# Another order of the same stages, with fewer changes between whole-array and small-tile products on TensorE

## The diff under test

The entries of SCHEDULE are put in another order; there are 864 of them before and after, and they are the same entries. Each engine issues the same instructions with the same waits, in another order. Counted over TensorE's stream, it goes between the whole array and small tiles 72 times instead of 86.

```diff
--- before.py
+++ after.py
@@ -222,65 +222,65 @@
 SCHEDULE = """
-1clear 0clear 0ctx_turn 0stats_ctx 0aggr_ctx 0square_ctx 1restof0 0stats_x 0power_ctx 0norm_keep 0restof0 0aggr_x
-0ctx_norm 0restof0 0square_x 0norm_turn 0power_x 1restof0 0norm 0dve_take 0ctx_keep 0turn 0k 0act_take 0consts 0q0
-0k_keep0 1stats_ctx 0v 0q_keep0 1aggr_ctx 0k_keep1 1square_ctx 0q1 0v_keep 1power_ctx 1ctx_turn 1stats_x 0q_keep1
-0mask0 1ctx_keep 1ctx_norm 0score0 0late_consts 1norm_keep 1norm_turn 0score1 0max0 1k 1aggr_x 0clamp0 1square_x 0max1
-1power_x 1mask_turn 1v 0max2 1mask_keep 0exp0 1norm 1turn 1v_keep 0clamp1 1k_keep0 1act_take 0flip0 0exp1 1dve_take
-1k_keep1 1q0 0max3 1q1 0first0 0clamp2 0total0 0flip1 1q_keep0 1q_keep1 0values0 0total1 0exp2 1mask0 1score0 0denom0
-0clamp3 0inv_denom0 0exp3 1score1 0total2 0spread0 0flip2 1max0 0first1 0flip3 0total3 0first2 0values1 1clamp0
-0first3 0denom1 0spin0 0inv_denom1 0values2 1max1 0spin_keep0 0spread1 0values3 1exp0 0spin1 1max2 0v 0settle0
-0spin_keep1 1clamp1 1clamp2 1max3 1exp1 0k 0settle1 1clamp3 1total0 0out 1exp2 1total1 1flip0 1exp3 0sum 1flip1
-0stats_post 1total2 1flip2 1first0 1first1 1denom0 1flip3 1inv_denom0 1total3 1spread0 1first2 1values0 0k_keep0
-1first3 1values1 1denom1 1spin0 1values2 1inv_denom1 0aggr_post 1spin_keep0 1spread1 1values3 0square_post 1settle0
-0power_post 1spin1 0v_keep 1v 1spin_keep1 1settle1 0k_keep1 1out 0post 0turn 1sum 1k 0act_take 0dve_take 0q_keep0
-1stats_post 1aggr_post 0q0 1square_post 0q1 1power_post 0mask1 0q_keep1 0mask3 1post 0mask0 1v_keep 0mask2 0score0
-1k_keep0 1k_keep1 1turn 0score1 1act_take 1dve_take 1bias 0max0 1q_keep0 1q0 0bias 0max1 1q1 1mask1 0clamp0 1q_keep1
-0max2 1mask3 0exp0 1mask0 1mask2 0clamp1 1score0 0clamp2 0max3 0exp1 1score1 1max0 0flip0 1max1 0exp2 0flip1 0clamp3
-0evac0 0exp3 0flip2 1clamp0 0evac1 0values0 0evac2 1exp0 0values1 0flip3 1clamp1 1max2 1exp1 0values2 0evac3 1flip0
-1max3 0values3 0lift0 1flip1 1clamp2 0lift1 1evac0 1exp2 0back0 1evac1 0back1 1values0 1clamp3 0denom0 1values1
-0denom1 1exp3 0inv_denom0 0inv_denom1 1flip2 0share0 0share1 0attend 1lift0 1evac2 1flip3 0att_keep 0out 1evac3
-1values2 0sum 1values3 0stats_post 1back0 1lift1 0aggr_post 1denom0 1back1 0gain 0restof2 1denom1 1inv_denom0
-0power_post 1inv_denom1 1share0 1share1 0post 1attend 0restof2 0stats_next 1att_keep 1out 0aggr_next 0power_next 0norm
-1sum 0turn 1restof2 1stats_post 0act_take 0bias 1restof2 1aggr_post 0dve_take 1power_post 0k 1gain 1post 0q0 0k_round
-1stats_next 0q1 0q_keep0 0k_part 0v 1aggr_next 0q_keep1 1power_next 1norm 0v_round 0q_widen0 0k_spread 1turn 0q_widen1
-0v_keep 1act_take 1dve_take 0score0 1bias 0score1 0max0 1q0 1k 1q_keep0 0clamp0 0max1 0exp0 1q1 0max2 1v 0clamp1 0max3
-1k_round 1q_widen0 0invert0 1v_round 0clamp2 1q_keep1 0exp1 1v_keep 1q_widen1 1k_part 0clamp3 0scale0 0weigh0
-1k_spread 0invert1 0exp2 0scale1 1score0 0round0 1score1 1max0 0weigh1 0flip0 1max1 0churn1of2 0exp3 0invert2 0round1
-0churn1of2 0scale2 1clamp0 0churn1of2 1max2 0weigh2 0churn1of2 0evac0 0flip1 1exp0 0invert3 0round2 0values0 0press3
-0flip2 1clamp1 0round3 1exp1 1invert0 0evac1 0flip3 1scale0 0evac2 0values1 1weigh0 0evac3 0values2 1max3 0values3 0v
-1invert1 1clamp2 1scale1 1exp2 0average 1weigh1 0out 1round0 1round1 0v_round 1invert2 1clamp3 1scale2 1exp3 1flip0
-1weigh2 0sum 0stats_next 0k 0aggr_next 1evac0 0power_next 0k_round 0norm 1round2 0turn 0v_keep 1flip1 0act_take
-0dve_take 0bias 0k_spread 1evac1 0q0 1invert3 0k_part 0q1 1press3 0q_keep0 0q_keep1 0q_widen0 0q_widen1 1round3
-0score0 0score1 1flip2 0max0 1flip3 0clamp0 1values0 1evac2 1values1 0exp0 1evac3 1values2 0max1 1values3 1v 0max2
-0clamp1 0invert0 0clamp2 0exp1 0scale0 1average 0weigh0 0max3 1out 0round0 0churn0of3 0exp2 0churn0of3 0invert1
-0clamp3 0flip0 0scale1 1sum 0weigh1 1k 1stats_next 1aggr_next 1power_next 0exp3 0invert2 0round1 0scale2 1norm 0flip1
-0evac0 0weigh2 1turn 0evac1 0values0 1act_take 0invert3 1dve_take 1k_round 1q0 1v_round 0press3 1k_spread 1q1 1q_keep0
-0round2 0values1 0round3 1q_keep1 0flip2 1q_widen0 1v_keep 0flip3 0evac2 0evac3 0values2 1k_part 0values3 1q_widen1
-0average 1score0 1score1 1max0 0out 0v 0sum 1clamp0 0stats_next 1exp0 0k 0aggr_next 1max1 0power_next 0norm 1clamp1
-0turn 0act_take 0dve_take 0bias 1max2 1exp1 0gate0 1bias 1max3 0k_keep0 1clamp2 0v_keep 1exp2 0gate1 0k_keep1 1invert0
-1invert1 1scale0 1weigh0 1invert2 0up0 1clamp3 1round0 1scale1 1weigh1 0gelu0 0up1 0gelu1 1round1 0mix0 1scale2 0mix1
-1weigh2 1flip0 0mix2 0down0 1evac0 1exp3 0mix3 1round2 0down1 1invert3 1press3 1round3 1flip1 0ff_sum 1flip2 1evac1
-1flip3 0stats_next 1values0 1evac2 1values1 0aggr_next 1evac3 1values2 0power_next 1values3 1v 0norm 1average 0turn
-1out 0act_take 0dve_take 1v_keep 0q0 1sum 0q1 0q_keep0 1stats_next 1k 0q_keep1 1aggr_next 1power_next 0score0 1norm
-1k_keep0 1turn 0score1 1act_take 1dve_take 1bias 1k_keep1 1gate0 0max0 0max1 0exp0 0max2 1gate1 0exp1 0max3 0exp2 1up0
-1gelu0 1up1 1mix0 1gelu1 1mix1 1down0 1mix2 0total0 1mix3 0exp3 1down1 0total1 0total2 0total3 0flip0 1ff_sum 0flip1
-1stats_next 0first0 1aggr_next 0values0 0first1 1power_next 0flip2 1norm 0inv_denom0 0inv_denom1 1turn 0spread0
-0values1 0bias 1act_take 1dve_take 0spin0 0spin_keep0 1q0 0spread1 0first2 0settle0 1bias 1q1 1q_keep0 0flip3 1q_keep1
-1score0 0first3 1score1 1max0 0spin1 0values2 0spin_keep1 1max1 0values3 1exp0 0settle1 1max2 0out 1exp1 1max3 1flip0
-0sum 1exp2 1flip1 0stats_next 0aggr_next 1total0 1first0 0power_next 1flip2 1exp3 0norm 1values0 1total1 0turn 1first1
-0dve_take 1flip3 1inv_denom0 1first2 1total2 1spread0 1values1 0act_take 1spin0 1total3 1values2 1spin_keep0 0k
-1first3 1inv_denom1 1spread1 0bias 1values3 0k_keep0 1spin1 0v 1settle0 1spin_keep1 1settle1 1out 0v_keep 0k_keep1 0q0
-1sum 0q1 0q_keep0 1stats_next 0mask1 0q_keep1 1aggr_next 0mask3 0mask0 1power_next 0mask2 0score0 1norm 1turn 0score1
-1act_take 1dve_take 1bias 0max0 1q0 0max1 1k 1q_keep0 0clamp0 0max2 0exp0 1v 1k_keep0 0clamp1 1k_keep1 0exp1 1q1
-0clamp2 1v_keep 0flip0 0max3 1q_keep1 1mask1 0first0 1mask3 0total0 1mask0 1mask2 0exp2 1score0 0total1 1score1
-0clamp3 0inv_denom0 0exp3 1max0 0spread0 0flip1 0total2 0flip2 0first1 1clamp0 0total3 0values0 1exp0 0values1
-0inv_denom1 0spin0 1max1 0flip3 0spread1 0spin_keep0 0first2 1max2 0spin1 0first3 1clamp1 0values2 1max3 0spin_keep1
-0values3 1exp1 1clamp2 0settle0 1flip0 0settle1 1clamp3 1total0 0out 1exp2 1total1 1flip1 0sum 1exp3 1flip2
-0stats_next 1inv_denom0 0aggr_next 1first0 1total2 1spread0 1flip3 0power_next 1first1 1values0 0norm 1first2 1values1
-1total3 1first3 1spin0 0turn 1spin_keep0 1values2 1inv_denom1 0dve_take 0act_take 1spread1 1values3 1settle0 1spin1
-0up0 1spin_keep1 1settle1 1out 0up1 1sum 0gelu0 1stats_next 1aggr_next 1power_next 0down0 0bias 0gelu1 1norm 1turn
-0down1 1act_take 1dve_take 1bias 1up0 0ff_sum 1up1 1gelu0 1down0 1gelu1 1down1 1ff_sum
+0stats_ctx 0stats_x 0aggr_ctx 0aggr_x 0square_ctx 0restof0 0power_ctx 0ctx_turn 0restof0 0ctx_norm 1restof0 0square_x
+0norm_turn 0power_x 0norm 0norm_keep 1restof0 0turn 0dve_take 1clear 0act_take 0consts 1stats_ctx 1aggr_ctx 0clear
+0ctx_keep 0q0 1square_ctx 0k 0v 0k_keep0 0q1 0k_keep1 0q_keep0 1stats_x 1power_ctx 0q_keep1 0v_keep 1ctx_turn 1aggr_x
+1ctx_norm 0mask0 1square_x 1norm_turn 0late_consts 0score0 0score1 1norm_keep 1mask_turn 0max0 1power_x 0max1 1norm
+0clamp0 1mask_keep 0max2 1v 1ctx_keep 1k 1turn 0clamp1 0exp0 1act_take 1dve_take 0max3 0clamp2 0flip0 1v_keep 1q0
+0exp1 1k_keep0 0clamp3 1q_keep0 1k_keep1 1q1 0exp2 1q_keep1 0flip1 1mask0 1score0 0total0 1score1 0total1 0exp3
+0first0 0flip2 0denom0 0total2 0total3 0first1 0flip3 1max0 0first2 0first3 0inv_denom0 0spread0 0values0 1clamp0
+0values1 1exp0 1max1 0denom1 0spin0 0values2 1max2 1clamp1 0inv_denom1 1max3 0spread1 0spin_keep0 0values3 1flip0
+1exp1 0spin1 0spin_keep1 1clamp2 0v 0settle0 1total0 1exp2 1clamp3 0settle1 1flip1 0out 1total1 0v_keep 1flip2 1denom0
+1total2 0k 1exp3 1inv_denom0 1flip3 0sum 1total3 1first0 1first1 1spread0 1values0 0stats_post 1first2 1denom1
+0aggr_post 1first3 1inv_denom1 1spread1 0square_post 0k_keep0 1values1 1values2 1spin0 1spin_keep0 1values3
+0power_post 1spin1 0post 0turn 0k_keep1 0mask3 0act_take 0mask1 1settle0 1spin_keep1 0dve_take 0q0 1settle1 0q_keep0
+0q1 0q_keep1 1out 1sum 1stats_post 0mask2 0mask0 0score0 1aggr_post 0score1 1v 1square_post 1power_post 0max0 1post
+1turn 0max1 1act_take 0clamp0 1k 0bias 1dve_take 0exp0 1q0 1q1 1q_keep0 1v_keep 1q_keep1 0flip0 0clamp1 1k_keep0
+1mask3 1k_keep1 1mask0 1mask1 1bias 0max2 1mask2 1score0 0exp1 0max3 1score1 0clamp2 0exp2 0clamp3 0evac0 1max0 0exp3
+0flip1 1max1 0flip2 0values0 1clamp0 0flip3 0evac1 1exp0 0evac2 0values1 0values2 1clamp1 0lift0 0back0 0evac3
+0values3 1flip0 1max2 0denom0 1clamp2 1max3 0inv_denom0 1exp1 1flip1 0lift1 0back1 1clamp3 0denom1 1exp2 0restof2
+0share0 0inv_denom1 0share1 1exp3 1flip2 0attend 1flip3 1evac0 1evac1 0att_keep 1evac2 0out 1evac3 0sum 1values0
```

(41 more changed lines are left out.)

## The computation

```python
def reference(x, ctx_1024, ...):
    x = _L0_xattn_ref(x, ctx, mask, ...)   # rmsnorm(x + attn(rmsnorm(x), rmsnorm(ctx)))
    x = _L1_xattn_ref(x, ctx, ctx, mask, ...)  # layernorm(x + attn(x, ctx)), weights multiplied by the mask
    x = _L2_xattn_ref(x, ctx, ...)         # x += attn_q(ln(x), ln(x)); x += attn_q(ln(x), ctx); x += gated ff(ln(x))
    x = _L3_xattn_ref(x, ctx, ...)         # x += attn(ln(x), ctx); x += attn(ln(x), causal mask); x += ff(ln(x))
    return x

# one attention, 16 heads of 16 features
scores = jnp.einsum('bhqd,bhkd->bhqk', q, k) * scale
attn = jax.nn.softmax(scores, axis=-1)
out = jnp.einsum('bhqk,bhkd->bhqd', attn, v).transpose(0, 2, 1, 3).reshape(B, T, D) @ Wo
```

## The kernel as it stood

| | before |
|---|---|
| time, median of 3 runs | 186.52 us (185.89 to 187.62) |
| time of the profiled execution | 186.32 us |
| its span, slowest of 8 cores (core 1) | 184.4 us (181.0 to 184.4) |
| TensorE busy (matmul) | 157.9 us, 86% |
| TensorE weight loads | 116.9 us, 63% |
| VectorE busy | 135.1 us, 73% |
| ScalarE busy | 116.8 us, 63% |
| GpSimd busy | 39.9 us, 22% |
| mean granted TensorE clock, core 1 | 0.954 |

### Its profile

One profiled execution on the slowest core, in us unless ns is written; L12 is line 12 of the kernel. 1 busy time (PEld: TensorE's weight loads), 2 busy tenths in 40 slices (PEclk: granted clock), 3 DMA queues, 4 the chain that ended last, 5 costly groups with the idle time before them and its releaser, 6 DMA issues.

```text
span 184.4 us, 3784 instructions; the slowest of 8 cores (181.0 to 184.4 us)
## 1 busy us (share of the span) xinstructions
PE 157.9 (86%) x1319; PEld 116.9 (63%) x1319; DVE 135.1 (73%) x428; ACT 116.8 (63%) x394; POOL 39.9 (22%) x66
## 2 busy tenths in 40 slices
PE   1599999999978736968877998999997999899994
PEld 1185676765636612754546995899665667569893
DVE  5368999689977969789797777664839669993300
ACT  0505898259713899956945991279569429996340
POOL 6211002130023143521602441110141220110400
PEclk9969999999999995597899999999999999999999
DMA  5849651619962429300000000000000000000000
GB/s 103 206 97 302 225 194 48 198 51 293 316 256 79 166 68 338 109 0 4 0 0 2 5 0 0 0 4 2 0 4 0 0 0 5 0 4 0 0 28 28
DMA packets 7306, 14.44 MB, mean 78 GB/s; under 512 B 1016, under 2 KB 5624, under 8 KB 6904
## 3 DMA queue, kind: packets, MB, share of 16 engines
q1 hardware_dynamic: 6704, 13.85, 24.2%
q10 hardware_dynamic: 584, 0.36, 0.9%
HBM read 13.95 MB, written 0.26 MB: 77 GB/s over the span
## 4 chain that ended last, share of the span: by engine, by line
PE 53%; ACT 24%; DVE 15%; issue 3%; DMA 2%; POOL 2%; DVEq 0%
ACT prob L938 9%; PE ps L631 8%; PE ps L818 8%; ACT prob L935 8%; PE ps L801 6%; PE ps L670 5%; PE ps L749 5%; PE ps L734 4%; PE ps L833 4%; PE ps L768 4%; PE ps L684 2%; DVE neg_max_raw L1165 2%; DMA ident<-in_ident 2%; DVE probT L1216 2%; POOL rstd L1340 2%
## 5 line engine op out<-in xcount | busy, mean ns | idle before, releaser
L938 ACT ACTIVATE prob<-ps,neg_max 128x128 f32<-128x128 f32 x128 | 35.0, 412 | 2.5 <-DVE neg_max L1176 1.3
L935 ACT ACTIVATE prob<-ps,neg_max,d_score 128x128 f32<-128x128 f32 x64 | 28.4, 485 | 5.8 <-DVE neg_max L1174 5.7
L1165 DVE TENSOR_REDUCE neg_max_raw<-ps 128x4 f32<-128x512 f32 x40 | 26.3, 680 | 2.1 <-PE ps L734 1.7
L818 PE MATMUL ps<-hT,w 128*128 128x128 f32 x192 | 22.5, 276 | 0.5 <-ACT hT L911 0.5
L818 PEld LDWEIGHTS ps<-hT,w 128*128 128x128 f32 x192 | 22.0, 192 | 1.2 <-ACT hT L911 1.1
L1340 POOL TENSOR_TENSOR rstd<-moments,power 128x1 f32<-128x1 f32 x14 | 7.8, 558 | 59.0 <-DVE moments L1073 59.0
L749 PE MATMUL ps<-ident,prob 128*128 128x128 f32 x128 | 19.1, 281 | 1.3 <-ACT prob L938 1.1
L631 PE MATMUL ps<-hT,weights 128*128 128x128 f32 x128 | 18.3, 289 | 1.4 <-DVE hT L1148 0.9
L631 PEld LDWEIGHTS ps<-hT,weights 128*128 128x128 f32 x128 | 16.3, 197 | 4.1 <-DVE hT L1148 1.6
L749 PEld LDWEIGHTS ps<-ident,prob 128*128 128x128 f32 x128 | 14.0, 141 | 5.6 <-ACT prob L938 3.6
L1361 POOL TENSOR_TENSOR prob<-prob,prob_scale 128x512 f32<-128x512 f32 x12 | 12.6, 1047 | 20.6 <-DVE prob_scale L1189 20.6
(11 more groups left out here) (134 smaller groups left out, 274.2 us busy)
## 6 DMA issues: line engine op xcount, KB each, us to landing
weights<-in_attention_weights SPq DMA_DIRECT2D x5, 768.0 KB, 9.0
w<-in_L_xattn_ff_w SPq DMA_DIRECT2D x1, 2048.0 KB, 12.4
w<-in_L_xattn_w SPq DMA_DIRECT2D x2, 1024.0 KB, 11.0
rvec<-in_row_constants SPq DMA_DIRECT2D x1, 1664.0 KB, 10.3
weights<-in_attention_weights SPq DMA_DIRECT2D x48, 32.0 KB
w<-in_L_xattn_ff_w SPq DMA_DIRECT2D x1, 1024.0 KB, 17.1
weights<-in_attention_weights SPq DMA_DIRECT2D x2, 256.0 KB, 7.5
prob<-in_ctx SPq DMA_DIRECT2D x2, 128.0 KB, 5.3
```

Source lines behind the costliest of these rows:

```text
L818: last = pe.matmul(dst[:, j * S:(j + 1) * S], w1[f.index][:, kt, c0:c0 + P], hT[b][:, kt, :], start=(kt == 0), stop=(kt == KT - 1))
L935: last = act.activation(prob[b][:, h, :], src, ACT.Exp, bias=bias, scale=d_score[:, i:i + 1], accum_out=sums[b][:, h:h + 1])
L938: last = act.activation(prob[b][:, h, :], src, ACT.Exp, bias=bias)
L1165: dve.tensor_reduce(dst[b][:, hs], heads_of(chunk_bank(b, c)), AX_X, ALU.max, negate=True).then_inc(done[b], 1)
```

## A guess before measuring

TensorE was taken as the limit outside the middle, about three quarters of the span. From 186.5 us, 1.1 us came off for fewer shape changes and 0.2 us for longer product runs: 185.2 us, between 181.0 and 189.2.

## Measured

Run time went up by 1.7%.

| | before | after |
|---|---|---|
| time, median of 4 runs each | 186.97 us | 190.09 us |
| ratio | | 1.0174 (95%: 1.0097 to 1.0251) |
| time of the profiled execution | 186.32 us | 189.38 us |
| its span, slowest core (core 1) | 184.4 us | 187.3 us |
| TensorE busy, core 1 | 157.9 us | 159.1 us |

The account below looks back on a forecast made before the run.

Parts of the forecast that it names:

- the prediction's own way to a slower end: Middle: TensorE left without work longer, clock low another 10 us, costing 3 to 4 us, 189.5 us; slower by over 1%: 0.29.
- The price of a change of array shape: TensorE, whole array against small tiles: each change costs 0.1 us, at most 0.19 us, read from eight L631 products.
- the first term: TensorE's whole stream: 14 changes of array shape removed at 0.1 us each, 1.4 us, at most 2.7 us.
- about three quarters of the gain reaches the end: Whole span: about three quarters is bound by TensorE, so 1.1 us of the saving should reach the end.
- The tail: From 174.73 us on, one batch's last feed-forward: it keeps its order.

## Looking back

### Why the prediction was wrong

The prediction was 185.2 us (181.0 to 189.2), a little faster; measured were 190.09 us, 1.7% slower (1.0097 to 1.0251).

**Main cause: a step that the prediction did not have.** Its sum has no term for the changed order on any engine but TensorE, and it gives no reason for that. The diff moves two memset stages of GpSimd (`1clear 0clear`) from the head of the order to a place behind the normalisation factor of x. There GpSimd's four memsets run from 6.46 to 9.23 us, and the VectorE instruction z<-x,rstd, which batch 0's queries and with them its scores need, took 2.83 us instead of 0.35 on five cores and 1.47 us on the other three. With this move alone made to the kernel before, z took 2.83 us on all cores, all passes up to pass 6 ended 0.9 us later, and the ratio was 1.0045 (1.001 to 1.008). With this move alone undone in the changed kernel, z took 0.35 us, the passes up to pass 6 ended 1.1 to 1.2 us earlier, and the ratio was 1.007 (1.0029 to 1.0111), against 1.0174 and 1.0135 in two measurements of the whole change. So the late clears are 0.9 to 1.2 us of a loss that the profiles show as 2.2 us on the median core. The prediction looked at TensorE's stream only, though the diff is one of all engines.

**Second cause: the new order of the middle (passes 2 to 4), where the prediction's own way to a slower end was mis-sized.** The prediction named as the strongest such way that TensorE's clock stays low longer in the quantised attentions, and gave it 3 to 4 us and 189.5 us in all. The longer low clock is there, but the whole middle costs about 1 us: with the new order from pass 2 on alone, the end of pass 4 came 1.2 us later and the ratio was 1.004 (1.0003 to 1.0078). From the end of pass 1 to the end of pass 4 of batch 1, TensorE spent 14 to 24 us at half clock in the changed kernel, against 7 to 14 us before. On cores of the kernel before, 7 us more at half clock mostly went with 75.8 in place of 74.7 us for that stretch. The prediction took some 5 us of TensorE work at half clock as lying wholly in the path. A likely reason that it does not, argued and not shown, is that other engines hold part of the path: from 70 to 80 us of the changed kernel VectorE was busy for 8.91 us and ScalarE for 9.24, TensorE for 7.60. How much of the 1 us is the clock and how much the order itself stays open. At equal half-clock time (14 us) six of nine cores with the old middle took 75.3 to 75.9 us and all eleven with the new one 75.6 to 75.8, which speaks for the clock. But one core with the new order and only 10 us at half clock took 75.5 us, where cores of the old order with 10 us took 74.6 to 75.3; single cores of the old order took 74.6 and 76.9 us at 14 us of half clock; and the old order without its filler products, whose removal lengthened the half-clock time, kept its time (ratio 1.000, 0.9954 to 1.0046).

**The price of a change of array shape, 0.1 to 0.19 us: not refuted, but it buys nothing.** The sum took 14 changes fewer (86 and 72); TensorE's stream in the traces has 84 and 74, which is 10 fewer, so that by the same price the first term is 1.0 us, not 1.4. From the end of pass 4 to the end of pass 6 of batch 1 the new order has 26 changes in place of 30. Core 1 of the kernel before and then of the changed kernel in that stretch, columns PE, PEld, DVE, ACT, POOL, clock, DMA:

```profile
131.35:169.31 37.96, 35.42 (x346) 24.75 (x345) 27.91 (x77) 28.28 (x87) 7.21 (x16) 1.00 0.01 2
134.35:172.28 37.93, 34.37 (x346) 24.87 (x345) 28.27 (x78) 28.27 (x89) 6.64 (x15) 1.00 0.01 2
```

TensorE's busy time fell by 1.05 us for the same 346 products, and the stretch is 0.03 us shorter. The gain turned into waits. What TensorE waited for there, before:

```profile
PE ps L801 <- DVE attT L1254: 0.7, 1, 0.7
```

and after (total, times, longest):

```profile
PE ps L801 <- DVE attT L1254: 1.6, 2, 1.2
PE ps L631 <- DVE hT L1148: 0.7, 1, 0.7
```

Over all rows of that view the waits sum to 2.3 us before and 3.5 us after.

**The step that failed in the sum is therefore "about three quarters of the gain reaches the end".** None of it is seen. The three quarters stood on no row: a TensorE busy share of 95% and more was taken as a bound, though from 40 to 50 us of the kernel before ScalarE was busy longer (9.67 us of 10) than TensorE (9.52). The two batches fill each other's gaps on TensorE; when its stream gets shorter, it waits for the VectorE and ScalarE stages of each batch, as the added waits show. With the new order of passes 0 and 1 alone (4 changes fewer, the clears first) the kernel also took the same time: ratio 0.9999 (0.9959 to 1.004).

**The tail was right.** From the addition that ends pass 7 of batch 0 to that of batch 1 it is 7.0 us in both kernels.

### What to carry to other kernels

When a reordering is costed, read the diff once for each engine, and first of all for the cheap stages that move: here two memset stages that nothing waited for cost about 1 us, more than the 10 saved changes on TensorE brought, since they ran beside a VectorE instruction on the path. Here the place that cost nothing was the start, while VectorE waits for the first loads. An engine that is 95% busy in two interleaved chains is not a bound by itself: look whether the same products in less busy time make the stretch shorter, or only move the waits.

### What the runs showed of the hardware

- GpSimd memsets hold up a VectorE instruction that reads and writes SBUF with a per-partition factor, and several of them in a row can hold it to the end of the last: 2.83 against 0.35 us on 19 of 24 cores in three profiles with the late clears, 1.47 us (two of the four memsets) on the other five. VectorE's own memsets beside the same GpSimd memsets in the kernel before were not stretched: L1004 took 0.26 us beside them and 0.26 us without them in the changed kernel.
- The granted clock in the records and the pace of products can differ. From 11 to 15 us the changed kernel's records show 1.00, and four L670 products took 1.91 us there; in the kernel before four L670 took 1.91 us as well, from 10.91 us on, and its records show 0.50 from 11 to 13 us. At full pace four take 1.03 us. Slow products occur with and without the late clears: behind an idle 2.51 us of TensorE with them, and at a shown clock of 1.00 in the kernel before too (eight products in 2.05 us on core 6). The Trainium skill, "TensorE: Matmul & The Clock Gate", section "Part 1: The HAM clock gate (the "warmup" mystery)", warns that such trace events have been seen to be unreliable; the trace fits that, with 1.91 us at a shown clock of 1.00, but does not show that the clock was low there.
- Cores that run the same program side by side differ by 7 us in half-clock time within one execution, and by 1.1 us in the length of the stretch from the second to the fifth sum of batch 1 (74.7 and 75.8 us).
- With the late clears alone, the granted clock was 0.81 on six of the eight cores from about 172 us on; on core 0 the last feed-forward then took 8.5 us from addition to addition, against 7.0 us on the cores of the kernel before.
